# A reciprocal root ahead of the keys' split on GpSimd, and the route's transposes ahead of an output block on TensorE

## The chip, the core and the metric

One core of a Trainium2 chip runs the kernel. The metric is the device time of one execution in microseconds. Five engines work side by side, each through its own list of instructions in the order in which the program gives them: TensorE (PE; PEld is its weight load), VectorE (DVE), ScalarE (ACT), GpSimd (POOL) and SyncE (SP). An instruction that has to wait for another engine waits for a semaphore, and everything behind it on its own engine waits too.

## The reference, cut to what matters

The input is 8 sequences of 256 tokens with 128 features. The tokens are normalised; on the normalised tokens run a linear attention with a decay mask, and a routed two-layer network with 32 experts, of which the one with the largest logit counts. Both are added to the input.

```python
xn = (x - mean) / sqrt(var + eps)
q, k, v = split(xn @ W_qkv.T + b_qkv)
att = (einsum('bqd,bkd->bqk', q, k) / sqrt(128) * M) @ v   # M[i, j] = 0.99**(i - j), 0 above the diagonal
e = argmax(xn @ router_w.T + router_b)
y = relu(relu(xn @ w1[e] + b1[e]) @ w2[e] + b2[e])
out = x + att + y
```

## The kernel before

The 2048 tokens are worked on in four groups of 512 (two sequences; `NG` = 4, `last` = 3). A group has four tiles of 128 tokens. Everything that a matmul reads as a product of two fp32 factors is split in a high and a low part (`..._hi`, `..._lo`), so that one product is three matmuls.

All 32 experts are computed at once, in eight blocks of four experts: `hidden(g, b)` multiplies group g's transposed tokens by block b's first weights (three 512-column matmuls, L544 to L546), `hidden_gate(g, b)` adds a term that is hugely negative for every expert but the token's own (L552), ScalarE takes the relu as the high half (L295), VectorE the low half (L375), and `output(g, b)` adds the block to `ps_y` (three matmuls, L563 to L566).

While group g's blocks are computed, the next group n = g + 1 is prepared between them:

- VectorE takes mean and variance (`norm_stats`, L380 to L388), GpSimd raises the variance to the power -1/2 (`norm_scale`, L243, a tile of 128x4), VectorE scales the four token tiles (`norm_apply`, L394), and TensorE transposes them into `ps_xk` (`transpose_x`, L598), each tile as soon as it is there. Behind the transposes on TensorE stand group g's scores (`score_products`, L635 to L639).
- The keys of group g are copied out by ScalarE (L312, L313); GpSimd makes their low part (`split_keys`, L254), which the scores need.
- The values of group n are split on GpSimd too (`split_values`, L248), and so are the scores (`split_scores`, L260).
- The one-hot route of group n is found on VectorE (`rank_top`, up to L436), transposed on TensorE by four short matmuls into `ps_xk` (`spread_route`, L615), copied out by ScalarE (`evacuate_route`, L318) and read by `hidden_gate(n, 0)`.

Each engine's order is written out by hand: for GpSimd in the loop at L277, for TensorE in the loop over g at its end. `norm_scale(n)` waits for the variance (`eps_ready`), `split_keys(g)` for the copied keys (`key_hi_ready`), `spread_route(n)` for the one-hot (`onehot_ready`), and `hidden_gate(n, 0)` for the copied route (`route_ready`).

Of the kernel before, what the change touches and what calls it, by code (L numbers as in the profile page):

```python
# [79 lines left out]
def wait(eng, sem, value):  # L80

    if value > 0:
        eng.wait_ge(sem, value)


def build(nc, x_d, xT_d, wattn_d, wvr_d, bvr_d, w1_d, w2_d, b_d, const_d, out_d):
    with ExitStack() as ctx:
# [114 lines left out]
        last = NG - 1  # L202
# [15 lines left out]
        @block.sync  # L218
        def _(sp):
            sp.dma_start(x[:, 0:GT], x_d[:, 0:GT]).then_inc(x0_in, 16)  # L220
            sp.dma_start(const[:, 0:C_MASK], const_d[:, 0:C_MASK]).then_inc(const_in, 16)
            sp.dma_start(w1[:], w1_d).then_inc(w1_in, 16)
            sp.dma_start(w2[:], w2_d).then_inc(w2_in, 16)
            sp.dma_start(const[:, C_MASK:], const_d[:, C_MASK:]).then_inc(mask_in, 16)
            sp.dma_start(x[:, GT:], x_d[:, GT:]).then_inc(xrest_in, 16)
            sp.dma_start(x_byT[:], xT_d).then_inc(xT_in, 16)
            for n in range(last):
                sp.wait_ge(out_ready, n + 1)
                sp.dma_start(cols(out_d, n), cols(outT, n)).then_inc(out_stored, 16)
            for h in range(2):  # L230
                sp.wait_ge(half_ready, h + 1)
                sp.dma_start(half(out_d, h), half(outT, h)).then_inc(out_stored, 16)
            sp.wait_ge(out_stored, 16 * (NG + 1))

        @block.gpsimd
        def _(pool):
            pool.memset(ones[:], 1.0).then_inc(ones_ready, 1)  # L237
            pool.memset(minus_half[:], -0.5).then_inc(half_set, 1)
            pool.dma_start(row_b[:, 0:D + E], bvr_d.partition_broadcast(P)).then_inc(bvr_in, 16)

            def norm_scale(n):
                wait(pool, eps_ready, n + 1)
                pool.tensor_tensor(rstd[:], var_eps[:], minus_half[:], ALU.pow).then_inc(rstd_ready, 1)  # L243

            def split_values(n):
                wait(pool, v_hi_ready, n + 1)
                wait(pool, att_mm, n - 1)
                pool.tensor_tensor(v_lo[n % 2][:], v[n % 2][:, 0:NT:2, :], v_hi[n % 2][:].bitcast(F32),  # L248
                                   ALU.subtract).then_inc(v_lo_ready, 1)

            def split_keys(n):
                wait(pool, key_hi_ready, n + 1)
                wait(pool, sc_mm, n)
                pool.tensor_tensor(keyT_lo[:], keyT[:, 0:NT:2, :], keyT_hi[:].bitcast(F32),  # L254
                                   ALU.subtract).then_inc(key_lo_ready, 1)

            def split_scores(n):
                wait(pool, sc_hi_ready, n + 1)
                wait(pool, att_mm, n)
                pool.tensor_tensor(sc0_lo[:], sc0[:], sc0_hi[:].bitcast(F32),  # L260
                                   ALU.subtract).then_inc(sc_lo_ready, 1)

            pool.wait_ge(half_set, 1)
            pool.wait_ge(parts_ready, 1)
            pool.tensor_tensor(bias_rest[:], bias[:], bias_parts[:], ALU.subtract).then_inc(rest_ready, 1)
            norm_scale(0)
            pool.wait_ge(parts_ready, 2)
            pool.tensor_tensor(bias_rest2[0:E, :], bias_rest[0:E, :], bias_parts[0:E, :],
                               ALU.subtract).then_inc(rest2_ready, 1)
            pool.wait_ge(w1_hi_ready, 2)  # L270
            pool.tensor_tensor(w1_lo[:, W1_FIRST:], w1[:, W1_FIRST:], w1_hi[:, W1_FIRST:].bitcast(F32),
                               ALU.subtract).then_inc(w1_lo_ready, 1)
            pool.wait_ge(w2_hi_ready, 2)
            pool.tensor_tensor(w2_lo[:, W2_FIRST:], w2[:, W2_FIRST:], w2_hi[:, W2_FIRST:].bitcast(F32),
                               ALU.subtract).then_inc(w2_lo_ready, 1)
            split_values(0)
            for g in range(NG):  # L277
                split_keys(g)
                if g < last:
                    norm_scale(g + 1)  # L280
                split_scores(g)
                if g < last:
                    split_values(g + 1)
# [249 lines left out]
        def _(pe):  # L533
# [3 lines left out]
            def hidden(g, b):  # L537

                k = g * NB + b
                w = slice(b * P, (b + 1) * P)  # L540
                acc = ps_hid[k % RP][:]
                wait(pe, hid_lo_ready, k + 1 - RP)
                wait(pe, xT_lo_ready, g + 1)
                pe.matmul(acc, w1_hi[:, w], cols(xT_hi, g), start=True, stop=False)  # L544
                pe.matmul(acc, w1_hi[:, w], cols(xT_lo, g), start=False, stop=False)  # L545
                pe.matmul(acc, w1_lo[:, w], cols(xT_hi, g), start=False, stop=False)  # L546

            def hidden_gate(g, b):

                k = g * NB + b  # L550
                wait(pe, route_ready, g + 1)
                pe.matmul(ps_hid[k % RP][:], gate[:, b * EB:(b + 1) * EB, :].rearrange("p e h -> p (e h)"),  # L552
                          cols(route, g), start=False, stop=True).then_inc(hid_mm, 1)
# [40 lines left out]
            def transpose_x(n):  # L594
                wait(pe, key_hi_ready, n)
                for t in range(NT):
                    wait(pe, xn_ready, NT * n + t + 1)
                    part = pe.transpose(ps_xk[:, t * P:(t + 1) * P], xn[:, t, :], ident)  # L598
                part.then_inc(xT_mm, 1)
# [10 lines left out]
            def spread_route(n):  # L610

                wait(pe, onehot_ready, n + 1)
                wait(pe, xT_lo_ready, n + 1)
                for t in range(NT):
                    part = pe.matmul(ps_xk[0:QE, t * P:(t + 1) * P],  # L615
                                     onehot[:, t].rearrange("p q e -> p (q e)"), ident_bf[:],
                                     start=True, stop=True)
                part.then_inc(route_mm, 1)
# [24 lines left out]
            def attention_products(n):  # L643
                wait(pe, sc_lo_ready, n + 1)
                wait(pe, v_lo_ready, n + 1)
                wait(pe, att_ready, n)
                for s in range(NS):
                    acc = ps_att[:, s * SEQ:(s + 1) * SEQ]
                    pe.matmul(acc, v_hi[n % 2][:, s, :], sc0_hi[:, s, :], start=True, stop=False)
                    pe.matmul(acc, v_hi[n % 2][:, s, :], sc0_lo[:, s, :], start=False, stop=False)  # L650
                    pe.matmul(acc, v_lo[n % 2][:, s, :], sc0_hi[:, s, :], start=False, stop=False)
                    part = pe.matmul(ps_att[:, s * SEQ + P:(s + 1) * SEQ], v[n % 2][:, 2 * s + 1, :], sc1[:, s, :],  # L652
                                     start=False, stop=True)
                part.then_inc(att_mm, 1)
# [33 lines left out]
            for g in range(NG):  # L688
                n = g + 1
                write_y = output if g < last else (lambda _, b: last_output(b))  # L690
                hidden(g, 3)
                hidden_gate(g, 3)
                write_y(g, 0)
                hidden(g, 4)
                hidden_gate(g, 4)
                write_y(g, 1)
                if g < last:
                    transpose_x(n)
                score_products(g)
                hidden(g, 5)  # L700
                hidden_gate(g, 5)
                write_y(g, 2)
                hidden(g, 6)
                hidden_gate(g, 6)
                if g < last:
                    row_products(n)
                write_y(g, 3)
                hidden(g, 7)
                hidden_gate(g, 7)
                write_y(g, 4)  # L710
                if g < last:
                    hidden(n, 0)
                attention_products(g)
                write_y(g, 5)
                if g < last:
                    spread_route(n)
                    hidden(n, 1)
                    hidden_gate(n, 0)
                    hidden_gate(n, 1)
                write_y(g, 6)  # L720
                write_y(g, 7)
                if g < last:
                    hidden(n, 2)
                    hidden_gate(n, 2)
                    key_products(n)
# [30 lines left out]
```

## Time and profile before

| | |
|---|---|
| timed runs | 94.72, 95.29, 95.41 us; median 95.29 |
| profiled execution | 94.97 us, of which the span from first to last instruction is 93.2 |
| busy TensorE, of the span | 91% |
| busy VectorE | 62% |
| busy ScalarE | 40% |
| busy GpSimd | 22% |

The difference between an execution's time and its span is what lies ahead of the first and behind the last instruction. Busy shares are averages over the whole span; the first 20 us are the load and the preparation of the weights, and after that one group takes 18.72 us.

### The profile page before, as it was taken

How to read it: one execution, taken by the hardware profiler on the slowest of the kernel's cores; microseconds unless marked ns; L12 is line 12 of the kernel's file. 1: busy time of each engine (PE TensorE's matmuls, PEld its weight loads, DVE VectorE, ACT ScalarE, POOL GpSimd, SP SyncE). 2: the span in 40 equal slices, each digit the busy share in tenths (PEclk: the TensorE clock that was granted, in tenths of full speed). 3: DMA queues.
4: the chain of work that ended last, by engine and by line, in shares of the span. 5: the costliest groups of instructions: out<-in, count | busy, mean ns of one | idle time of the engine just before them, and what ended most of it. 6: DMA issues, size and time to landing. Idle time of an engine off the chain costs nothing.

```text
span 93.2 us, 1296 instructions
## 1 busy us (share of the span) xinstructions
PE 84.6 (91%) x437; PEld 65.3 (70%) x437; DVE 57.9 (62%) x155; ACT 37.0 (40%) x73; POOL 20.4 (22%) x27
## 2 busy tenths in 40 slices
PE   5958899669799999999999999999999998999960
PEld 5936696336678796766787967667878676878950
DVE  0065539794969995719689957187897174283530
ACT  0515630984074207452642074526520745243100
POOL 4017060485005001260050002610500023005000
PEclk9999999999999999999999999999999999999998
DMA  1999950000000000020000000200000002000003
GB/s 22 199 305 414 441 222 0 0 0 0 4 0 7 0 0 0 0 113 0 0 4 7 0 0 0 113 0 0 0 0 7 0 0 113 0 0 0 0 0 113
DMA packets 2181, 4.85 MB, mean 52 GB/s; under 512 B 256, under 2 KB 1136, under 8 KB 2048
## 3 DMA queue, kind: packets, MB, share of 16 engines
q1 hardware_dynamic: 1728, 4.42, 12.8%
q10 hardware_dynamic: 400, 0.28, 1.1%
q0 software_dynamic: 48, 0.08, 0.6%
q8 instruction: 3, 0.05, 0.2%
q14 instruction: 2, 0.02, 0.1%
HBM read 3.73 MB, written 1.05 MB: 51 GB/s over the span
## 4 chain that ended last, share of the span: by engine, by line
PE 76%; DVE 10%; DMA 5%; issue 2%; ACT 2%; POOL 1%; DVEq 1%
PE ps_hid L552 7%; PE ps_hid L544 7%; PE ps_hid L546 6%; PE ps_hid L545 6%; PE ps_y L564 6%; PE ps_y L566 5%; PE ps_y L563 5%; DMA x<-in_x 5%; PE ps_xk L598 5%; PE ps_a L606 3%; PE ps_b L606 3%; DVE hid_lo L375 2%; PE ps_b L639 2%; PE ps_att L652 2%; DVE stats L380 2%
## 5 line engine op out<-in xcount | busy, mean ns | idle before, releaser
L375 DVE SCALAR_TENSOR_TENSOR hid_lo<-ps_hid,hid_hi 128x512 fp32r<-128x512 f32 x32 | 21.7, 689 | 12.6 <-ACT hid_hi L295 12.3
L295 ACT ACTIVATE hid_hi<-ps_hid 128x512 fp32r<-128x512 f32 x32 | 19.0, 598 | 22.1 <-PE ps_hid L552 22.1
L544 PE MATMUL ps_hid<-xT_hi,w_hi 128*128 128x512 f32 x32 | 13.7, 430 | 0.9 <-DVE w_lo L496 0.9
L563 PE MATMUL ps_y<-hid_hi,w_hi 128*128 128x512 f32 x24 | 12.8, 535 | 0.0
L545 PE MATMUL ps_hid<-xT_lo,w_hi 128*128 128x512 f32 x32 | 12.7, 398 | 0.0
L546 PE MATMUL ps_hid<-xT_hi,w_lo 128*128 128x512 f32 x32 | 12.6, 394 | 0.0
L552 PE MATMUL ps_hid<-route,gate 96*128 96x512 bf16 x32 | 11.6, 389 | 0.8 <-DVE gate L490 0.8
L260 POOL TENSOR_TENSOR sc_lo<-sc,sc_hi 128x512 fp32r<-128x512 f32 x4 | 5.1, 1276 | 20.8 <-ACT sc_hi L323 20.8
L564 PE MATMUL ps_y<-hid_hi,w_lo 128*128 128x512 f32 x24 | 9.5, 395 | 0.0
L566 PE MATMUL ps_y<-hid_lo,w_hi 128*128 128x512 f32 x24 | 9.5, 394 | 0.0
L394 DVE TENSOR_SCALAR xn<-x,mv,rstd 128x128 f32<-128x128 f32 x16 | 4.8, 360 | 6.7 <-POOL rstd L243 6.7
L552 PEld LDWEIGHTS ps_hid<-route,gate 96*128 96x128 bf16 x32 | 2.8, 97 | 8.4 <-issue 6.3
L248 POOL TENSOR_TENSOR v_lo<-v,v_hi 128x256 fp32r<-128x256 f32 x4 | 3.5, 864 | 21.9 <-ACT v_hi L306 21.9
L544 PEld LDWEIGHTS ps_hid<-xT_hi,w_hi 128*128 128x128 f32 x32 | 6.2, 193 | 2.2 <-issue 1.3
L318 ACT ACTIVATE route<-ps_xk 96x512 bf16<-96x512 f32 x4 | 2.4, 592 | 12.5 <-PE ps_xk L615 12.5
L546 PEld LDWEIGHTS ps_hid<-xT_hi,w_lo 128*128 128x128 f32 x32 | 6.1, 192 | 1.5
L380 DVE BATCH_NORM_STATS2 stats<-x 128x6 f32<-128x128 f32 x16 | 3.5, 279 | 5.5 <-DMA x<-in_x 5.5
L545 PEld LDWEIGHTS ps_hid<-xT_lo,w_hi 128*128 128x128 f32 x32 | 6.2, 194 | 0.9
L658 PE MATMUL ps_hid<-ones 128*128 128x128 f32 x22 | 5.6, 435 | 1.0 <-POOL ones L237 1.0
L300 ACT ACTIVATE xT<-ps_xk 128x512 f32<-128x512 f32 x4 | 2.4, 598 | 8.5 <-PE ps_b L639 7.7
L658 PEld LDWEIGHTS ps_hid<-ones 128*128 128x128 f32 x22 | 5.1, 334 | 1.0 <-POOL ones L237 1.0
L563 PEld LDWEIGHTS ps_y<-hid_hi,w_hi 128*128 128x128 f32 x24 | 4.7, 195 | 0.8
(119 smaller groups left out, 162.8 us busy)
## 6 DMA issues: line engine op xcount, KB each, us to landing
w<-in_w SPq DMA_DIRECT2D x2, 512.0 KB, 7.4
x_byT<-in_xT SPq DMA_DIRECT2D x1, 1024.0 KB, 10.8
x<-in_x SPq DMA_DIRECT2D x1, 768.0 KB, 9.1
outT_d<-outT SPq DMA_DIRECT2D x3, 256.0 KB, 2.5
x<-in_x SPq DMA_DIRECT2D x1, 256.0 KB, 4.8
outT_d<-outT SPq DMA_DIRECT2D x2, 128.0 KB, 2.1
wattn<-in_wattn ACTq DMA_DIRECT2D x1, 129.0 KB, 4.9
const<-in_const SPq DMA_DIRECT2D x1, 128.0 KB, 7.7
```

Of the source, the lines that this page charges most:

```text
L295: act.activation(hid_hi[:, b, :], ps_hid[k % RP][:], ACT.Relu).then_inc(hid_hi_ready, 1)
L375: dve.scalar_tensor_tensor(hid_lo[:, b, :], ps_hid[k % RP][:], 0.0, hid_hi[:, b, :].bitcast(F32), ALU.max, ALU.subtract).then_inc(hid_lo_r ...
L380: part = dve.bn_stats(stats[:, t, :], x[:, n * GT + t * P:n * GT + (t + 1) * P])
L544: pe.matmul(acc, w1_hi[:, w], cols(xT_hi, g), start=True, stop=False)
L545: pe.matmul(acc, w1_hi[:, w], cols(xT_lo, g), start=False, stop=False)
L546: pe.matmul(acc, w1_lo[:, w], cols(xT_hi, g), start=False, stop=False)
L552: pe.matmul(ps_hid[k % RP][:], gate[:, b * EB:(b + 1) * EB, :].rearrange("p e h -> p (e h)"), cols(route, g), start=False, stop=True).then ...
L563: pe.matmul(ps_y[:], w2_hi[:, w], hid_hi[:, b, :], start=False, stop=False)
L564: pe.matmul(ps_y[:], w2_lo[:, w], hid_hi[:, b, :], start=False, stop=False)
L566: pe.matmul(ps_y[:], w2_hi[:, w], hid_lo[:, b, :], start=False, stop=b == NB - 1).then_inc(hid_used, 1)
L606: part = pe.matmul(bank[:, (t % 2) * SEQ:(t % 2) * SEQ + VW], xT[:, t, :], row_w[:], start=True, stop=True)
L658: pe.matmul(ps_hid[0][:, 0:P], ones[:], ones[:], start=True, stop=True)
```

## The change

In GpSimd's loop, `norm_scale(g + 1)` moves from behind `split_keys(g)` to ahead of it. In TensorE's loop, `spread_route(n)` moves from behind `output(g, 5)` (`write_y(g, 5)`) to ahead of it, directly behind the attention's products. No instruction is added, removed or given another size, and the waits inside the moved steps stay with them.

```diff
@@ GpSimd's loop @@
             for g in range(NG):
+                if g < last:
+                    norm_scale(g + 1)
                 split_keys(g)
-                if g < last:
-                    norm_scale(g + 1)
                 split_scores(g)
                 if g < last:
                     split_values(g + 1)
@@ TensorE's loop @@
                 if g < last:
                     hidden(n, 0)
                 attention_products(g)
+                if g < last:
+                    spread_route(n)
                 write_y(g, 5)
                 if g < last:
-                    spread_route(n)
                     hidden(n, 1)
                     hidden_gate(n, 0)
                     hidden_gate(n, 1)
```

## Rows read from the trace of the kernel before

**Rows 1.** The page: busy us (share) and instructions; the chain that ended last, by engine.

```profile
PE 84.6 (91%) x437; PEld 65.3 (70%) x437; DVE 57.9 (62%) x155; ACT 37.0 (40%) x73; POOL 20.4 (22%) x27
...
PE 76%; DVE 10%; DMA 5%; issue 2%; ACT 2%; POOL 1%; DVEq 1%
```

**Rows 2.** Timeline of PE: start us, us, instruction; in brackets idle time and who ended it.

```profile
23.90 1.00 PE L598 MATMUL ps_xk<-const,xn 128*128 128x128 f32 x4 [0.57 <-DVE xn L394]
...
42.30 0.39 PE L566 MATMUL ps_y<-hid_lo,w_hi 128*128 128x512 f32 x1
42.62 1.01 PE L598 MATMUL ps_xk<-const,xn 128*128 128x128 f32 x4
43.51 0.36 PE L635 MATMUL ps_a<-xT_hi,keyT_hi 128*128 128x256 f32 x1
```

**Rows 3.** Timeline of PEld in narrow windows: weight loads of transposes one, two, four, and L635.

```profile
42.58 0.14 PEld L598 LDWEIGHTS ps_xk<-const,xn 128*128 128x128 f32 x1 [0.33 <-issue]
...
42.78 0.14 PEld L598 LDWEIGHTS ps_xk<-const,xn 128*128 128x128 f32 x1
...
43.29 0.14 PEld L598 LDWEIGHTS ps_xk<-const,xn 128*128 128x128 f32 x1
43.47 0.19 PEld L635 LDWEIGHTS ps_a<-xT_hi,keyT_hi 128*128 128x128 f32 x1
```

**Rows 4.** Timeline of DVE, groups 0 and 1.

```profile
23.41 1.12 DVE L394 TENSOR_SCALAR xn<-x,mv,rstd 128x128 f32<-128x128 f32 x4 [1.30 <-POOL rstd L243]
...
31.68 0.56 DVE L436 TENSOR_TENSOR onehot<-rank,top_rank 128x384 bf16<-128x384 f32 x1
...
34.73 0.17 DVE L388 TENSOR_SCALAR var_eps<-mv 128x4 f32<-128x4 f32 x1
...
39.19 0.69 DVE L375 SCALAR_TENSOR_TENSOR hid_lo<-ps_hid,hid_hi 128x512 fp32r<-128x512 f32 x1 [0.46 <-ACT hid_hi L295]
42.12 1.12 DVE L394 TENSOR_SCALAR xn<-x,mv,rstd 128x128 f32<-128x128 f32 x4 [2.24 <-POOL rstd L243]
```

**Rows 5.** Timeline of POOL, groups 0 and 1.

```profile
18.87 1.24 POOL L248 TENSOR_TENSOR v_lo<-v,v_hi 128x256 fp32r<-128x256 f32 x1
...
22.19 1.01 POOL L243 TENSOR_TENSOR rstd<-var_eps,minus_half 128x4 f32<-128x4 f32 x1 [0.97 <-DVE var_eps L388]
...
37.00 0.74 POOL L248 TENSOR_TENSOR v_lo<-v,v_hi 128x256 fp32r<-128x256 f32 x1 [7.29 <-ACT v_hi L306]
40.39 0.74 POOL L254 TENSOR_TENSOR keyT_lo<-keyT,keyT_hi 128x256 fp32r<-128x256 f32 x1 [2.65 <-ACT keyT_hi L313]
41.08 1.01 POOL L243 TENSOR_TENSOR rstd<-var_eps,minus_half 128x4 f32<-128x4 f32 x1
```

**Rows 6.** Chain that ended last, 44 to 45 us: start us, us, what.

```profile
44.45 0.44 PE ps_b L639 x4
```

**Rows 7.** Timeline of all engines, 33.5 to 36.3 us, around the route of group 1.

```profile
33.74 0.48 PE L563 MATMUL ps_y<-hid_hi,w_hi 128*128 128x512 f32 x1
...
34.52 0.39 PE L615 MATMUL ps_xk<-ident_bf,onehot 128*96 128x128 bf16 x4
...
34.94 0.59 ACT L318 ACTIVATE route<-ps_xk 96x512 bf16<-96x512 f32 x1 [2.87 <-PE ps_xk L615]
35.03 0.39 PE L545 MATMUL ps_hid<-xT_lo,w_hi 128*128 128x512 f32 x1
...
35.26 0.40 PE L546 MATMUL ps_hid<-xT_hi,w_lo 128*128 128x512 f32 x1
35.59 0.11 PEld L552 LDWEIGHTS ps_hid<-route,gate 96*128 96x128 bf16 x2 [0.36 <-ACT route L318]
```

**Rows 8.** Timeline in narrow windows: VectorE beside GpSimd, at the start and before group 0.

```profile
8.57 0.63 DVE L394 TENSOR_SCALAR xn<-x,mv,rstd 128x128 f32<-128x128 f32 x1
8.64 0.48 POOL L268 TENSOR_TENSOR bias_rest<-bias_rest,bias_parts 32x160 f32<-32x160 f32 x1 [0.36 <-ACT bias_parts L335]
...
18.83 0.68 DVE L496 TENSOR_TENSOR w_lo<-w,w_hi 128x512 fp32r<-128x512 f32 x1
```

More of the change, by code:

```diff
@@ L277, in _ @@
             for g in range(NG):
-                split_keys(g)
                 if g < last:
                     norm_scale(g + 1)
+                split_keys(g)
                 split_scores(g)
```

## The prediction

> **What bounds the kernel now.** I read the page first: TensorE is busy 84.6 us of a span of 93.2, the chain that ended last runs on PE for 76% of the span, and no other engine is above 62% [rows 1]. From the first output block on, TensorE has almost no gaps, so a change to the other engines pays only where PE waits for them, and what PE gains there is kept, because the next thing PE does is another matmul. So I looked on PE's timeline for places where the start to start distance is longer than the work, and at what ended each wait.
>
> There are two such places per group, and one in the first group that is larger.
>
> First, the four transposes of the next group's normalised tokens (L598). With a full supply PE starts a 512-column matmul every 0.23 us (35.03 to 35.26 in [rows 7]). The matmul ahead of the transposes starts at 42.30, so the first transpose could start at 42.53; it starts at 42.62, and the scores behind it (L635) at 43.51 [rows 2]. The four are paced from outside: VectorE's four scalings (L394) take 1.12 us, one every (1.12 - 0.34) / 3 = 0.26 us (one alone takes about 0.34), and start at 42.12, after a wait of 2.24 us for GpSimd's reciprocal root [rows 4]. The root runs at 41.08 for 1.01 us, directly behind the keys' split at 40.39 (0.74 us) [rows 5]. Its input, the variance, had been there since 34.90 [rows 4], and GpSimd was free from 37.74 to 40.39 [rows 5]. So the root is late only because of its place in GpSimd's order. Groups 1 and 2 both look like this.
>
> In group 0 it is different: the root starts at 22.19 after a wait of 0.97 us for the variance, not for the split [rows 5], and PE idles 0.57 us ahead of the transposes at 23.90 [rows 2].
>
> Second, the route. Its transposes (L615) start at 34.52, ScalarE copies them out from 34.94 to 35.53, and the gate matmul's weight load starts at 35.59 after a wait of 0.36 us on that copy. The matmul ahead started at 35.26, so the gate could have started at 35.49: PE loses about 0.1 us, three times [rows 7].
>
> **Part 1, the root ahead of the split, groups 1 and 2.** GpSimd can start the root at 37.74, behind the value split, and end it at 38.75. VectorE is then held by its own work, the low half that ends at 39.19 + 0.69 = 39.88 [rows 4]; the scalings run from about 39.8 to 40.9 and all four tiles are there 1.6 us before PE asks for the first at 42.53. The wait of 0.09 us goes, and the transposes run at PE's own pace. That pace does not show in the trace, as every transpose here waits for its tile, so it is bounded. From below: the fp32 matmuls of the same 128 columns in L639 pass at 0.44 / 4 = 0.11 us [rows 6]. From above: the second transpose's weights load 0.20 us after the first's, and that one too waited for its tile. In between: behind the last transpose's load (43.29) the next load, which waits for nothing, starts at 43.47, 0.18 us on [rows 3]. I take 0.17, nearest to that row. The block now takes 43.51 - 42.53 = 0.98 us. Then it takes three spacings and the 0.22 us from the last transpose to L635 (43.29 to 43.51): 3 x 0.17 + 0.22 = 0.73. Gain 0.25 per group, 0.16 at a spacing of 0.20 and 0.43 at 0.11. Two groups: **-0.50 us** (-0.32 to -0.86).
>
> The keys' split keeps its time there, since its keys come at 40.39 and the root has ended at 38.75. It now meets VectorE's scalings (39.8 to 40.9) instead of running alone. If one holds the other back for the split's whole 0.74 us, the scalings end by 41.7 and the split by 41.9; PE wants them at 42.5 and 43.1. That is hidden by at least 0.8 us.
>
> **Part 1, group 0.** Nothing is gained: the root waits for the variance. But the split, which was done before the root, is now queued behind a waiting root: it runs from about 23.15 (the root ends at 23.20, and neighbours overlap by 0.05, as at 41.08) to 23.88, just when VectorE scales from 23.41 [rows 4, 5]. Do the two disturb each other? At the start of the kernel one scaling met a GpSimd subtraction of 0.48 us (8.64 to 9.12): that scaling took 0.63 us instead of 0.34 and ended at 9.20, 0.08 after the subtraction [rows 8]. By the same pattern the first scaling here ends at 23.88 + 0.08 = 23.96 instead of 23.75: **+0.21 us**, and PE, already idle for this tile, passes it on in full. Bounds: 0 if they don't meet, and +0.47 if the scaling starts anew at 23.88 (23.88 + 0.34 - 23.75). The score matmuls would want the split's result 0.89 us behind the transposes, at 24.79 (as 42.62 to 43.51), so the split itself is not late.
>
> The Trainium skill states the cause in its page SBUF — State Buffer, section Who interferes with whom: VectorE and GpSimd share one port pair as an exclusive lock, and whoever issues first keeps it for the whole instruction. It names tensor_scalar among the VectorE operations that can take that pair. By the rule the 8.57 row is a blocked scaling, and the moved split, which issues first, blocks group 0; without it the sum would be better by the 0.21.
>
> **Part 2, the route's transposes ahead of output block 5.** No instruction is added. They would start at about 33.74, where the output's matmul starts now, 0.78 us before 34.52. Their one-hot input is ready at 32.24 [rows 4], 1.5 us before, so output block 5 is not held behind a wait. ScalarE waited 2.87 us idle for them [rows 7] and has nothing queued ahead, so its copy ends near 34.75 and the gate's wait is gone with 0.7 us to spare. Gain 35.59 - 35.49 = 0.10, three groups: **-0.30 us**. What it may cost is a weight load in the open: L615 to L545 takes 0.51 us, where four 128-column and one 512-column pass come to 0.23 + 0.23, so some 0.05 us shows behind short matmuls. The transposes now stand behind attention's short matmuls instead of a 512-column one, so up to 0.06 per group could come back (0.18 in all), or nothing. I take nothing, since the load exposed behind them stays one load.
>
> **Sum.** -0.50 + 0.21 - 0.30 = -0.59 us. On the profiled execution: 94.97 - 0.59 = 94.38. That execution lies 0.32 under the median of the three timed runs (94.72 to 95.41); the middle of all four readings is 95.13. I put the forecast on that: 94.54, and I write 94.6, as the timed median lies above it. What is late next: on PE nothing; every other input checked above stands over 0.6 us ahead.
>
> **The rivals.**
> *Fast transposes* (0.24): weight loads hide behind the transposes as they do behind L639's passes. Then the block gains 0.43 twice: -0.86 - 0.30 + 0.21 = -0.95, or -1.16 without a collision: 95.13 less these is 94.18 to 93.97. For it speaks [rows 6], against it the 0.18 in [rows 3].
> *Transposes that have VectorE's pace anyway* (0.15): only the waits of 0.09 go. -0.18 - 0.30 + 0.21 = -0.27: 94.86. Against it stands the spacing of 0.20 between the first two loads. The Trainium skill's TensorE: Matmul & The Clock Gate, Part 4, gives about 275 ns for a 128x128 bf16 transpose in a kernel; by that figure as a pace (an estimate) the block would not shrink at all, which the 0.20 contradicts.
> *The route's move gives its gain back* (0.08): 0.18 of the 0.30 goes to exposed loads. -0.41: 94.72.
> *The collision in group 0 decides* (0.05), the slower side. A GpSimd split of this size once took 1.24 us, beside a VectorE subtraction that began just before it [rows 8, 5]. Stretched so, the moved split ends at 24.39, and a scaling that starts anew ends at 24.73, +0.98. From +0.80 on it eats all gains (0.50 + 0.30); here it gives +0.18: 95.31.
> *The change doesn't do what it says* is true in group 0 and is in the sum.
>
> **How the numbers follow.** The forecast has 0.48. The range takes in the fast transposes without a collision (93.97) and the collision (95.31), and a tenth on either side for the readings: 93.9 to 95.4. One per cent, 0.95 us, is about what a measurement of this kernel can tell from no change. Only the fast transposes reach it, nearly all of them given the readings' scatter, and a little of the forecast: faster 0.26. Slower by 1% needs a collision far beyond 0.98 or an unlucky median: 0.04. Same: 0.70.
>
> **What would show it.** In groups 1 and 2 the root stands at the value split's end, VectorE's wait of 2.2 us for it is gone, and the block from the first L598 to L635 falls from 0.89 to about 0.73. In group 0 the split follows the root, and the first scaling takes some 0.55 us. The route's copy ends before the gate is reached, and the three waits on it are gone. Wrong would be: a transposes' block of 0.55 (fast), or unchanged (own pace); a first scaling of 0.34 us in group 0 (no collision), or PE idle there by 0.5 us more; a new wait at the scores for the split's result.

## The result, and the profile after

The changed kernel takes 93.56 us (median of 4 runs, 93.39 to 93.69), the kernel before 95.27 (median of 4, 94.72 to 95.41): ratio 0.9845, 95% interval 0.9816 to 0.9873, so it is faster by 1.2 to 1.8 us. The forecast was 94.6 with a range of 93.9 to 95.4, so the result lies 0.3 us below the range; the change is of the forecast sign and two to three times its size.

The profiled execution took 93.69 us, with a span of 91.9. Its page has the same shape as before [rows 1]: PE is still the chain, and VectorE's share of the chain falls from 10% to 7%.

```profile
PE 82.3 (90%) x437; PEld 64.7 (70%) x437; DVE 58.8 (64%) x155; ACT 37.0 (40%) x73; POOL 20.7 (23%) x27
...
PE 76%; DVE 7%; DMA 5%; ACT 3%; POOL 2%; issue 2%; DVEq 0%
```

The place to look is PE's timeline, which answers to [rows 2]:

```profile
24.06 1.01 PE L598 MATMUL ps_xk<-const,xn 128*128 128x128 f32 x4 [0.79 <-DVE xn L394]
...
42.39 0.40 PE L566 MATMUL ps_y<-hid_lo,w_hi 128*128 128x512 f32 x1
42.63 0.60 PE L598 MATMUL ps_xk<-const,xn 128*128 128x128 f32 x4
42.98 0.36 PE L635 MATMUL ps_a<-xT_hi,keyT_hi 128*128 128x256 f32 x1
```

In group 1 the first transpose follows the matmul ahead of it after 0.24 us (0.32 before), and the scores start 0.35 us behind it (0.89 before). I call this stretch, from the first L598 to L635, the block. In group 0 the idle time ahead of the transposes has grown from 0.57 to 0.79 us. The weight loads of transposes two, three and four, in narrow windows, answer to [rows 3]; they follow each other after 0.11 us, where it was 0.20 to 0.26. The fourth transpose itself starts at 42.96:

```profile
42.63 0.14 PEld L598 LDWEIGHTS ps_xk<-const,xn 128*128 128x128 f32 x1
...
42.74 0.14 PEld L598 LDWEIGHTS ps_xk<-const,xn 128*128 128x128 f32 x1
...
42.85 0.14 PEld L598 LDWEIGHTS ps_xk<-const,xn 128*128 128x128 f32 x1
...
42.96 0.27 PE L598 MATMUL ps_xk<-const,xn 128*128 128x128 f32 x1
```

GpSimd's and VectorE's timelines answer to [rows 5] and [rows 4]. The root of group 2 stands right behind the value split, at 37.79; VectorE's scalings start at 39.91 with no wait, and they and the split at 40.48 disturb each other (1.54 us for the four instead of 1.12, 0.88 for the split instead of 0.74) without reaching PE. In group 0 the split follows the root, and the first scaling takes 0.57 us. In both places a held scaling ends 0.08 to 0.09 us behind the split (23.92 and 23.83 in group 0, 41.44 and 41.36 in group 1).

```profile
22.13 1.01 POOL L243 TENSOR_TENSOR rstd<-var_eps,minus_half 128x4 f32<-128x4 f32 x1 [2.08 <-DVE var_eps L388]
23.11 0.72 POOL L254 TENSOR_TENSOR keyT_lo<-keyT,keyT_hi 128x256 fp32r<-128x256 f32 x1
...
37.09 0.74 POOL L248 TENSOR_TENSOR v_lo<-v,v_hi 128x256 fp32r<-128x256 f32 x1 [7.22 <-ACT v_hi L306]
37.79 1.01 POOL L243 TENSOR_TENSOR rstd<-var_eps,minus_half 128x4 f32<-128x4 f32 x1
40.48 0.88 POOL L254 TENSOR_TENSOR keyT_lo<-keyT,keyT_hi 128x256 fp32r<-128x256 f32 x1 [1.68 <-ACT keyT_hi L313]
```

```profile
23.35 0.57 DVE L394 TENSOR_SCALAR xn<-x,mv,rstd 128x128 f32<-128x128 f32 x1 [1.30 <-POOL rstd L243]
...
39.91 1.54 DVE L394 TENSOR_SCALAR xn<-x,mv,rstd 128x128 f32<-128x128 f32 x4
...
40.67 0.77 DVE L394 TENSOR_SCALAR xn<-x,mv,rstd 128x128 f32<-128x128 f32 x1
```

The route, which answers to [rows 7]: the copy ends at 35.03, 0.65 us before the gate, and the gate follows its neighbour after 0.23 us instead of 0.33. "issue" now stands where the wait on ScalarE stood.

```profile
34.01 0.39 PE L615 MATMUL ps_xk<-ident_bf,onehot 128*96 128x128 bf16 x4
...
34.44 0.59 ACT L318 ACTIVATE route<-ps_xk 96x512 bf16<-96x512 f32 x1 [2.17 <-PE ps_xk L615]
35.45 0.40 PE L546 MATMUL ps_hid<-xT_hi,w_lo 128*128 128x512 f32 x1
35.68 0.12 PEld L552 LDWEIGHTS ps_hid<-route,gate 96*128 96x128 bf16 x2 [0.28 <-issue]
```

**Where the time went.** The stretch ahead of the first output block differs between runs for reasons of its own (last section). So I measure each profile from the start of group 0's first output matmul (L561) to the start of the last matmul (L589); below I call this the stretch. The first two rows are of the kernel before, the last two of the changed kernel:

```profile
20.62 0.38 PE L561 MATMUL ps_y<-route,bias_parts 96*128 96x512 bf16 x1
...
89.69 0.28 PE L589 MATMUL ps_xk<-hid_lo,w_hi 128*128 128x256 f32 x1
```

```profile
20.57 0.38 PE L561 MATMUL ps_y<-route,bias_parts 96*128 96x512 bf16 x1
...
88.42 0.28 PE L589 MATMUL ps_xk<-hid_lo,w_hi 128*128 128x256 f32 x1
```

Before it is 20.62 to 89.69 = 69.07 us, after 20.57 to 88.42 = 67.85: -1.22. It splits up as follows, from the starts of L561, L598 and L635 in each group. Starts are read to 0.01 us, so a difference can be off by 0.01 or 0.02:

```
stretch                             before   after   difference
group 0, L561 to L598                 3.28    3.49      +0.21    moved split beside the scalings
group 0, L598 to L635                 0.89    0.89       0.00
L635 of group 0 to L598 of group 1   17.83   17.68      -0.15    route's wait, and 0.08 ahead of L598
group 1, L598 to L635                 0.89    0.35      -0.54    transposes
L635 of group 1 to L598 of group 2   17.83   17.67      -0.16    as above
group 2, L598 to L635                 0.89    0.36      -0.53    transposes
L635 of group 2 to the last matmul   27.46   27.41      -0.05    route's wait
sum                                  69.07   67.85      -1.22
```

### The profile page after: what moved, and what is told of

It reads as the page before. It is cut to its first block, busy times and chain, and to the rows that moved or that the text cites. A ratio compares the mean times of both kernels' runs of the same rounds, so it can differ in the third digit from the quotient of the medians.

```text
span 91.9 us, 1296 instructions
## 1 busy us (share of the span) xinstructions
PE 82.3 (90%) x437; PEld 64.7 (70%) x437; DVE 58.8 (64%) x155; ACT 37.0 (40%) x73; POOL 20.7 (23%) x27
## 4 chain that ended last, share of the span: by engine, by line
PE 76%; DVE 7%; DMA 5%; ACT 3%; POOL 2%; issue 2%; DVEq 0%
PE ps_hid L544 8%; PE ps_hid L546 8%; PE ps_hid L545 7%; PE ps_hid L552 7%; PE ps_y L563 6%; PE ps_y L564 6%; PE ps_y L566 6%; DMA x<-in_x 5%; PE ps_xk L598 4%; PE ps_a L606 3%; PE ps_b L606 3%; POOL rstd L243 2%; DVE hid_lo L375 2%; PE ps_b L639 2%; PE ps_att L652 2%
## 5 line engine op out<-in xcount | busy, mean ns | idle before, releaser
L394 DVE TENSOR_SCALAR xn<-x,mv,rstd 128x128 f32<-128x128 f32 x16 | 5.7, 417 | 2.2 <-POOL rstd L243 2.2
L445 DVE SCALAR_TENSOR_TENSOR sc<-ps_a,route_rows,const 128x256 f32<-128x256 f32 x8 | 3.5, 480 | 3.0 <-PE ps_b L639 3.0
```

Source lines behind the costliest of these rows:

```text
L394: dve.tensor_scalar(xn[:, t, :], x[:, n * GT + t * P:n * GT + (t + 1) * P], mv[:, t, 0:1], rstd[:, t:t + 1], ALU.subtract, ALU.mult).then_ ...
```

## The experiments

Each was timed against the kernel before on its own chip. For differences of tenths I use the same stretch of the profile, L561 to the last matmul:

```
version                                stretch, us   to before   ratio of the times, 95% interval
before                                    69.07
changed kernel                            67.85        -1.22     0.9845  0.9816 to 0.9873
changed kernel again                      67.83        -1.24     0.9880  0.9850 to 0.9910
root alone                                68.08        -0.99     0.9867  0.9832 to 0.9902
route alone                               68.82        -0.25     0.9986  0.9960 to 1.0012
split first in group 0                    67.60        -1.47     0.9842  0.9811 to 0.9873
all four tiles first (on before)          69.91        +0.84     1.0165  1.0117 to 1.0213
transposes twice                          68.70        -0.37     0.9943  0.9912 to 0.9974
split behind the scalings in group 0      68.25        -0.82     0.9925  0.9893 to 0.9958
statistics early                          66.80        -2.27     0.9782  0.9742 to 0.9821
```

**The root alone.** The kernel before, with only GpSimd's loop changed:

```diff
             for g in range(NG):
+                if g < last:
+                    norm_scale(g + 1)
                 split_keys(g)
-                if g < last:
-                    norm_scale(g + 1)
```

> Only the root is moved ahead of the split; the route's transposes stay behind output block 5. Theory 1 (the transposes were paced by VectorE's scalings; supplied in time, the four pass at 0.11 us each and the scores follow at once): the block from the first transpose to the scores falls from 0.89 to about 0.36 us in groups 1 and 2, with the 0.09 us wait ahead of it 0.62 per group, less 0.21 us of collision in group 0: -1.03 us, the waits on the route stay at 0.36 us of weight load. Rival (supplied transposes still take 0.17 us each, and the rest of the gain came from the route's move): -0.29 us.

Measured: 94.12 us (median), -0.99 in the stretch. Its timeline in group 1 has the short block, and the wait on the route as before:

```profile
35.91 0.11 PEld L552 LDWEIGHTS ps_hid<-route,gate 96*128 96x128 bf16 x2 [0.37 <-ACT route L318]
...
42.85 0.60 PE L598 MATMUL ps_xk<-const,xn 128*128 128x128 f32 x4
43.21 0.37 PE L635 MATMUL ps_a<-xT_hi,keyT_hi 128*128 128x256 f32 x1
```

Theory 1 (-1.03) holds, the rival (-0.29) falls: the root's place alone brings the short block.

**The route alone.** The kernel before, with only TensorE's loop changed:

```diff
                 attention_products(g)
+                if g < last:
+                    spread_route(n)
                 write_y(g, 5)
                 if g < last:
-                    spread_route(n)
                     hidden(n, 1)
```

> Only the route's transposes are moved ahead of output block 5; the root stays behind the split. Theory 1: the gate's matmul follows its neighbour in 0.23 us instead of 0.33, three times: -0.30 us. Rival (the route's move carried most of the gain): about -1.0 us. A third case (the weight loads behind short matmuls give it back): -0.12 us.

Measured: 95.16 us, ratio 0.9986, not told from no change by the times; -0.25 in the stretch, 0.07 to 0.09 in each of three groups. This is the predicted -0.30 less a few hundredths; the case with the loads (-0.12) is further off. The two parts add up in the stretch: -0.99 and -0.25 make -1.24, and both together give -1.22 to -1.24.

**The split first in group 0.** Both parts, but group 0 keeps the old order on GpSimd:

```diff
             for g in range(NG):
+                if g == 0:
+                    split_keys(g)
                 if g < last:
                     norm_scale(g + 1)
-                split_keys(g)
+                if g > 0:
+                    split_keys(g)
```

> Both parts of the change, but in group 0 GpSimd splits the keys ahead of the root, as before; from group 1 on the root goes first. Theory 1 (in group 0 the moved split holds the first scaling back): the first scaling of group 0 takes 0.34 us instead of 0.57, TensorE idles about 0.57 us ahead of the transposes instead of 0.79, and the time is 0.21 us below that of the changed kernel, about 1.5 us below the kernel before. Rival (the longer scaling costs nothing, since something later takes it up): the time of the changed kernel.

Measured: 93.91 us against 94.31 for the changed kernel on the same chip, and -0.23 to -0.25 in the stretch (67.60 against 67.83 and 67.85). The four scalings of group 0 take 0.344 to 0.346 us each, and PE's wait ahead of the transposes (L601 here) is the old one:

```profile
24.70 1.01 PE L601 MATMUL ps_xk<-const,xn 128*128 128x128 f32 x4 [0.57 <-DVE xn L397]
```

So the moved split did cost group 0 its 0.21 us, or a few hundredths more, and nothing later had taken it up.

**The changed kernel again**, on the chip of the three above.

> The changed kernel itself, on the same chip as the three others, as the mark for them. Its profiled spans differ by 1.3 us and its medians by 1.7 us from those of the kernel before; theory 1 has -1.24 + 0.21 - 0.30 = -1.33 us. If the medians' 1.7 us were the right figure, a gain of 0.4 us would lie outside the three terms.

Measured: 94.31 us, 1.13 under the kernel before there; -1.24 in the stretch. The first comparison's medians lay 1.71 apart. Both intervals (1.2 to 1.8, and 0.9 to 1.4) hold the stretch's 1.23, so the three terms account for the change within what the times can tell. Nothing in the profiles calls for a fourth term; that the rest of the first 1.71 is scatter is the simplest reading, and not shown.

**All four tiles first.** The kernel before, with one wait of TensorE moved; the root stays late:

```diff
             def transpose_x(n):
...
+                wait(pe, xn_ready, NT * n + NT)
                 for t in range(NT):
-                    wait(pe, xn_ready, NT * n + t + 1)
                     part = pe.transpose(...)
```

> The kernel before, with one wait moved: TensorE waits for all four scaled tiles of a group ahead of its first transpose, instead of for each tile ahead of its own. The root stays late. Theory 1 (a transpose that waits for its tile hides neither its own weight load nor the next one's; supplied ones pass at 0.11 us): the four start some 0.7 us later, but pass as a block, 0.36 us from the first L598 to L635 instead of 0.89, so L635 starts only about 0.2 us later in each group although the first transpose is held back by 0.7; with the slower start of the kernel +1 us or a little more. Rival (the faster block after the change comes from something else that the early root brought, such as VectorE not writing tiles beside the transposes; the pace of a transpose is 0.17): block of 0.73, L635 0.55 us later in each group, +2 us.

Measured: 96.67 us; +0.84 in the stretch, and the rest ahead of it, where the first group's transposes are held back too (they end 0.7 us later than before, counted from VectorE's first statistics). TensorE's timeline in group 1:

```profile
45.20 0.63 PE L598 MATMUL ps_xk<-const,xn 128*128 128x128 f32 x4 [0.70 <-DVE xn L394]
...
45.55 0.27 PE L598 MATMUL ps_xk<-const,xn 128*128 128x128 f32 x1
45.58 0.37 PE L635 MATMUL ps_a<-xT_hi,keyT_hi 128*128 128x256 f32 x1
```

The block is 0.38 us although the root is as late as before. PE now waits 0.70 us at one place, and yet the scores start only 0.27 to 0.29 us later in each of the three groups. Theory 1 said 0.36 and 0.2, the rival 0.73 and 0.55. So the short block needs no early root.

One thing this run leaves open: here, as in the changed kernel, VectorE's scalings are over before the transposes start, so a transpose might also have been slowed by a scaling beside it. The trace of before speaks against that. This is its last scaling in group 1:

```profile
42.90 0.34 DVE L394 TENSOR_SCALAR xn<-x,mv,rstd 128x128 f32<-128x128 f32 x1
```

It ends at 43.24, and the last transpose's weight load starts 0.05 us later, at 43.29 [rows 3]; the second and third loads stand 0.05 us behind the ends of their tiles in the same way. So each transpose starts as soon as its tile is there, and the 0.26 us between them is the scalings' pace. The 0.22 us behind the last one passes with no scaling beside it.

**The transposes twice.** The changed kernel; groups 2 and 3 transpose each tile a second time into the same place:

```diff
             def transpose_x(n):
...
-                for t in range(NT):
-                    wait(pe, xn_ready, NT * n + t + 1)
-                    part = pe.transpose(...)
+                for _ in range(2 if n > 1 else 1):
+                    for t in range(NT):
+                        wait(pe, xn_ready, NT * n + t + 1)
+                        part = pe.transpose(...)
```

> The changed kernel, with the four transposes of groups 2 and 3 issued twice (the second time over the first, same result): eight more transposes that never wait. Theory 1: 0.11 us each, +0.88 us against the changed kernel, the block from the first L598 to L635 0.36 + 0.44 = 0.80 us. Rival (0.17 us each, as forecast): +1.36 us, block 1.04. TensorE has nothing in these stages that could hide them.

Measured: 94.71 us; the stretch is 0.85 to 0.87 us longer than the changed kernel's two, and the block (L599 and L636 here) goes from 0.35 to 0.79:

```profile
43.23 1.03 PE L599 MATMUL ps_xk<-const,xn 128*128 128x128 f32 x8
44.02 0.37 PE L636 MATMUL ps_a<-xT_hi,keyT_hi 128*128 128x256 f32 x1
```

Eight more transposes for 0.86 us are 0.11 each, and four more in one block for 0.44 us are 0.11 too. This is the pace that the trace of before did not show.

**The split behind the scalings in group 0.** The changed kernel, with one more wait on GpSimd:

```diff
                 if g < last:
                     norm_scale(g + 1)
+                if g == 0:
+                    pool.wait_ge(xn_ready, 2 * NT)
                 split_keys(g)
```

> The changed kernel, but in group 0 GpSimd's split of the keys also waits for VectorE's four scalings. Theory 1: the first scaling of group 0 takes 0.34 us again and the transposes start 0.21 us earlier, but the split, 0.73 us behind the last scaling, is now what the scores wait for: L635 of group 0 some 0.45 us later than in the changed kernel, so +0.45 us. Rival (the scaling takes longer for another reason than the split beside it): the first scaling stays at 0.57 us.

Measured: 94.61 us (median of all ten runs); +0.40 to +0.42 in the stretch against the changed kernel's two, where +0.45 was expected. The lines here are numbered two higher:

```profile
23.90 1.12 DVE L396 TENSOR_SCALAR xn<-x,mv,rstd 128x128 f32<-128x128 f32 x4 [1.30 <-POOL rstd L243]
...
24.39 1.01 PE L600 MATMUL ps_xk<-const,xn 128*128 128x128 f32 x4 [0.57 <-DVE xn L396]
...
25.09 0.72 POOL L254 TENSOR_TENSOR keyT_lo<-keyT,keyT_hi 128x256 fp32r<-128x256 f32 x1 [1.40 <-DVE xn L396]
...
25.91 0.36 PE L637 MATMUL ps_a<-xT_hi,keyT_hi 128*128 128x256 f32 x1 [0.52 <-POOL keyT_lo L254]
```

The scalings are undisturbed (1.12 us for four) and PE's wait for them is 0.57 again, but the scores now wait 0.52 us for the split. Once more it is the split beside the scaling that costs the 0.21. The split is hidden in group 0 of the changed kernel only because it ends 1.1 us ahead of the scores there (23.83 and 24.95); moved further back it is what they wait for.

**Statistics early.** The experiments say that an early supply of scaled tiles pays 0.5 us for the block, plus the wait ahead of it, in each group that has it; group 0 was still missing, because its variance comes late. The version with the split first in group 0, and on VectorE:

```diff
+            dve.wait_ge(xrest_in, 16)
+            norm_stats(1)
             hidden_lo(0, 1)
             hidden_lo(0, 2)
-            dve.wait_ge(xrest_in, 16)
-            norm_stats(1)
```

> The version with the split ahead of the root in group 0 only, and VectorE's statistics of group 1 moved ahead of the low halves of blocks 1 and 2 of group 0, so that group 0's root does not wait for the variance either. Theory 1: group 0 behaves as groups 1 and 2 do: TensorE's idle 0.57 us ahead of the transposes goes and their block shrinks from 0.89 to about 0.4 us, about 1 us below that version, 2.4 us below the kernel before. Rival (the later low halves hold TensorE back at blocks 4 and 5 of group 0): half of that or less, with a new wait of TensorE on L375.

Measured: 93.17 us, ratio 0.9782 (0.9742 to 0.9821), the fastest version of the study; -0.80 in the stretch against the version it is built on, where 1 was expected.

```profile
22.56 0.50 PE L547 MATMUL ps_hid<-xT_hi,w_hi 128*128 128x512 f32 x1 [0.18 <-DVE hid_lo L378]
...
24.29 0.60 PE L601 MATMUL ps_xk<-const,xn 128*128 128x128 f32 x4
24.65 0.37 PE L638 MATMUL ps_a<-xT_hi,keyT_hi 128*128 128x256 f32 x1
```

Group 0's block is 0.36 us like the others, and the wait of 0.57 is gone. The rival's wait is there too, but small: PE idles 0.18 us for a low half that now comes later, about what is missing from 1.

## Why the prediction was wrong in size

Each gain and the cost came where they were forecast. One term of the sum was far too small.

- **The wait that goes: right.** The root stands behind the value split, VectorE's wait of 2.24 us for it is gone, and 0.08 to 0.09 us go ahead of the transposes, as forecast.
- **The pace of supplied transposes: mis-sized, and this is the step that failed.** The sum took a spacing of 0.17 us and kept the 0.22 us from the last transpose to L635, so a block of 0.73 and a gain of 0.25 per group. Measured: spacing 0.11, and 0.02 to 0.03 from the last transpose (42.96) to L635 (42.98); the block is 0.35 and the gain 0.62, twice: -1.23 instead of -0.50. I chose 0.17 because the load behind the last transpose started 0.18 us after it and "waits for nothing". But the last transpose itself had waited for its tile, so this interval too belongs to the starved stretch. With all four tiles at hand and the root still late, the interval shrinks to 0.03 (45.55 to 45.58). How a transpose's wait delays the load behind it is not shown. In that run the first transpose has waited too, and yet the second follows it after 0.14 us, not 0.22; between the last transpose and L635 the program has four more waits (L627 to L630), and no run tells their part.
- **The bound was wrong too.** The rival "fast transposes" had the right spacing, 0.11 from L639, but kept the 0.22 as if it were the transposes' own. So its gain of 0.43 per group, which set the low end of the range, was no bound. Of the measured 0.62, 0.08 came ahead of the first transpose, 0.35 between the four (0.68 to 0.33) and 0.19 behind the last.
- **VectorE's pace anyway.** This falls: a supplied transpose costs 0.11 us, while a single one is recorded with 0.27 to 0.33. The 275 ns that the Trainium skill's TensorE: Matmul & The Clock Gate, Part 4, gives for another type agree with the recorded duration of a supplied one (0.27), and are no pace.
- **The collision in group 0: right**, +0.21 forecast, +0.21 measured, in mechanism and place: the first scaling takes 0.57 us (forecast about 0.55), and without the split beside it 0.34. The rule of the Trainium skill's SBUF — State Buffer, section Who interferes with whom, agrees with this: here the split begins first (23.11 against 23.35), and the held scaling ends just behind it (23.92 and 23.83). The runs show that the two hinder each other, not which port they share. The row at 8.57, from which the size came, fits the rule less well than the prediction says: that scaling's record begins 0.07 us ahead of the subtraction's, and since the records of neighbouring scalings overlap by 0.08, the order can't be read from them. In groups 1 and 2 split and scalings meet as well, hidden as said.
- **The route: right**, -0.25 in the stretch where -0.30 was forecast: the wait was 0.09 per group, not quite the 0.10 of the sum, and no exposed loads came back beyond hundredths.
- **The decided slower side** (collision over 0.80) did not come; the collision was a quarter of that.

With the transposes' term at -1.23 the same sum gives -1.23 + 0.21 - 0.30 = -1.32, and the stretch shows -1.22. From the readings' middle that is 93.8 to 93.9, at the end of the range; the first runs' median lies a further 0.3 below. That part is not explained by the terms; the same change measured 1.71 us in the first comparison and 1.13 in the second, so a comparison of medians can be off by that much.

## What to carry to other kernels

When short instructions wait one by one for their inputs, neither their spacing nor the interval to the next instruction is their own cost: much of it may go when the input comes early. Bound the gain by the pace of like instructions that wait for nothing, and set the interval behind the last of them at most to the same pace (here it was 0.03 us), not to what the starved trace shows. And when a step moves ahead of another on GpSimd, look at what VectorE does in the step's new place: a split that ran alone before cost 0.21 us when it stood beside a scaling that TensorE was waiting for.

## What the runs showed that I had not expected

The stretch ahead of the first output block differs by 0.85 us between profiles of versions that do the same work there (L561 at 20.57 to 21.42), and most of it is the landing of the first tile of x: VectorE's first statistics start at 5.52 us in the trace before, 5.59 in that of the changed kernel, 6.24 in the same kernel's second trace, 6.27 with the split first in group 0, and L561 follows 15.0 to 15.2 us later in all four. It does so in four of the other six profiles; the other two are all four tiles first (16.3), where the first transposes are held back and the slow pace below lasts longer, and the transposes twice (15.5, below). A gain of a few tenths can hide in that, so stretches of the profile between two marks tell more than the times.

TensorE's granted clock, as the page records it, fell to its lower level early in some runs and not in others. The page's line of granted clock, of the kernel before and of the changed kernel:

```profile
PEclk9999999999999999999999999999999999999998
```

```profile
PEclk9996558999999999999999999999999999999999
```

Between 10 and 13 us the changed kernel's profile has 0.50 (1.2 GHz) and that of before 1.00 (2.4 GHz). Ahead of that TensorE had idled 1.15 us for its first weights (0.94 in the profile before). Yet the matmuls run at the same pace there. The same four (L606) take 1.41 us in both, first row before and second row changed kernel, and half of that later at 1.00 (third row, before):

```profile
11.03 1.41 PE L606 MATMUL ps_a<-row_w,xT 128*128 128x161 f32 x4 [0.35 <-ACT xT L300]
...
10.96 1.41 PE L606 MATMUL ps_a<-row_w,xT 128*128 128x161 f32 x4 [0.35 <-ACT xT L300]
...
28.56 0.71 PE L606 MATMUL ps_a<-row_w,xT 128*128 128x161 f32 x4
```

So in this stretch the recorded clock does not tell how fast TensorE ran. In these two profiles the slow pace costs nothing visible: TensorE starts the route's first transposes (16.01 and 15.96) 0.1 us behind their one-hot, and the first output block at 20.62 and 20.57. In the profile of the transposes twice, whose page shows 1.00 here too, 512-column matmuls still start 0.43 us apart at 15 us (0.23 later on):

```profile
14.72 0.63 PE L544 MATMUL ps_hid<-xT_hi,w_hi 128*128 128x512 f32 x1
15.15 0.63 PE L545 MATMUL ps_hid<-xT_lo,w_hi 128*128 128x512 f32 x1
```

There the one-hot is ready at 16.04 and TensorE reaches the route's transposes only at 16.59, and L561 follows the first statistics after 15.5 us, not 15.0 to 15.2. Why the slow pace lasts longer in some runs is not shown.
